# A graph network of 32 small graphs: A's two halves both ahead of the W1 product, and the order of its neighbours

### Which function is being tuned?

```python
h = relu(layernorm(x))                                  # 32 graphs, x 256x256, adj 256x256
x = x + relu(concat(h, adj @ h / deg(adj)) @ Wab.T)     # layer 0: sums R, residual x1
h = relu(layernorm(x))                                  # h2
H = (adj != 0);  Be = 1 / H.sum(axis=1);  Dn = 1 / (H @ adj[0])
A = H @ diag(Be) @ H.T                                  # as the kernel groups it
g = relu(Dn * (A @ h @ W1.T) + b1)                      # hidden: 512 wide
y = Dn * (A @ (layernorm(g) @ W2.T)) + b2 + h           # q = layernorm(g) @ W2.T
x = x + y
```

### Which lines change?

TensorE takes both halves of A of the next graph ahead of `hidden`, and in each half the two matmuls with B's high half ahead of those with its low half; B's low half is counted chunk by chunk, and A's second half now waits for q's first sum by name. ScalarE makes uT's high half ahead of B's low half, adj's high half ahead of the two relus, and Be's high half, which VectorE made. VectorE takes q's two sums ahead of uT's low half, hT's low half between the two `conv1`, and `residual` and A's first low half behind the second `conv1`. GpSimd takes adj's low half ahead of `norm2`.

```diff
@@ -350,7 +350,7 @@
             def B_low_first():
                 pool.wait_ge(Be_lo_ready, 1)
                 pool.tensor_tensor(B_lo[:, :, 0:N], HT[:, :, :].bitcast(F32),
-                                   Be_lo[:, :].unsqueeze(2).to_broadcast([P, NC, N]), ALU.mult).then_inc(B_lo_ready, 1)
+                                   Be_lo[:, :].unsqueeze(2).to_broadcast([P, NC, N]), ALU.mult).then_inc(B_lo_ready, NC)
 
             def q_low(g):
                 for c in range(NC):
@@ -415,10 +415,10 @@
                     q_low(done)
                 if far.exists:
                     rstd_1(far)
+                if ahead.exists:
+                    adj_low(ahead)
                 if first.exists:
                     norm2(first)
-                if ahead.exists:
-                    adj_low(ahead)
                 if first.exists and done.exists:
                     h2_low(first)
                 if b.exists:
@@ -563,6 +563,10 @@
                                        bias=nmean3[:, c:c + 1], accum_out=var3[:, c:c + 1])
                 i.then_inc(var3_ready, 1)
 
+            def Be_high(g):
+                act.wait_ge(Be_ready, g.count(1))
+                act.activation(Be_hi[:, :], Be[:, :], ACT.Copy).then_inc(Be_hi_ready, 1)
+
             def B_high(g):
                 act.wait_ge(Be_ready, g.count(1))
                 if g.plus(-1).exists:
@@ -575,15 +579,15 @@
             def B_low(g):
                 act.wait_ge(Be_lo_ready, g.count(1))
                 for c in range(NC):
-                    i = act.activation(B_lo[:, c, 0:N], HT[:, c, :].bitcast(F32), ACT.Copy, scale=Be_lo[:, c:c + 1])
-                i.then_inc(B_lo_ready, 1)
+                    act.activation(B_lo[:, c, 0:N], HT[:, c, :].bitcast(F32), ACT.Copy,
+                                   scale=Be_lo[:, c:c + 1]).then_inc(B_lo_ready, 1)
 
             def step(b):
                 done, first, ahead = b.plus(-1), b.plus(1), b.plus(2)
+                if b.exists:
+                    uT_high(b)
                 if first.exists and done.exists:
                     B_low(first)
-                if b.exists:
-                    uT_high(b)
                 if done.exists:
                     for c in range(NC):
                         q_high(done, c)
@@ -593,11 +597,11 @@
                     hT_high(ahead)
                 if first.exists:
                     A_high(first, 0)
+                if ahead.exists:
+                    adj_high(ahead)
                 if b.exists:
                     for c in range(NC):
                         relu_g(b, c)
-                if ahead.exists:
-                    adj_high(ahead)
                 if b.exists:
                     gT_high(b, 0)
                 if first.exists:
@@ -613,6 +617,7 @@
                 if first.exists:
                     h2_high(first)
                 if ahead.exists:
+                    Be_high(ahead)
                     V_high(ahead, 1)
                     Q_copy(ahead, 1)
                 if b.exists:
@@ -815,8 +820,8 @@
             def B_low(g):
                 dve.wait_ge(Be_lo_ready, g.count(1))
                 for c in range(NC):
-                    i = dve.tensor_scalar(B_lo[:, c, 0:N], HT[:, c, :].bitcast(F32), Be_lo[:, c:c + 1], None, ALU.mult)
-                i.then_inc(B_lo_ready, 1)
+                    dve.tensor_scalar(B_lo[:, c, 0:N], HT[:, c, :].bitcast(F32), Be_lo[:, c:c + 1], None,
+                                      ALU.mult).then_inc(B_lo_ready, 1)
 
             def gT_low(g, c):
                 low_half(gT_hi_ready, g.count(NC, c + 1), gT_lo[:, c, :, :], ps_gT[c], gT_hi[:, c, :, :], gT_lo_ready)
@@ -840,34 +845,28 @@
                 done, first, ahead, next_ = b.plus(-1), b.plus(1), b.plus(2), b.plus(4)
                 if ahead.exists:
                     centre_xT(ahead)
+                if done.exists:
+                    dve.wait_ge(rstd3_ready, done.count(1))
+                    final_q(done, 0)
+                    final_q(done, 1)
                 if b.exists:
                     uT_low(b)
                 if first.exists:
                     degrees(first)
-                if done.exists:
-                    dve.wait_ge(rstd3_ready, done.count(1))
-                    final_q(done, 0)
-                if first.exists:
                     deg_rec(first)
-                if done.exists:
-                    final_q(done, 1)
-                if first.exists:
                     aggregate(first)
-                    residual(first)
                 if b.exists:
                     dve.wait_ge(Dn_ready, b.count(1))
                     conv1(b, 0)
-                if first.exists:
-                    A_low(first, 0)
+                if ahead.exists:
+                    hT_low(ahead)
                 if b.exists:
                     conv1(b, 1)
                 if first.exists:
+                    residual(first)
                     stats_2(first)
-                if first.exists:
                     dve.wait_ge(stats2_ready, first.count(1))
-                if ahead.exists:
-                    hT_low(ahead)
-                if first.exists:
+                    A_low(first, 0)
                     aggr_2(first)
                 if ahead.exists:
                     H_T(ahead)
@@ -890,7 +889,6 @@
                 if next_.exists:
                     aggr_1(next_)
                 if ahead.exists:
-                    Be_high(ahead)
                     V_low(ahead, 0)
                 if first.exists:
                     D_n(first)
@@ -948,8 +946,8 @@
                 conv1(g0, 0)
                 aggregate(g1)
                 conv1(g0, 1)
+                residual(g1)
                 hT_low(g2)
-                residual(g1)
                 stats_2(g1)
                 H_T(g2)
                 dve.wait_ge(stats2_ready, 2)
@@ -964,7 +962,6 @@
                 h2_low(g1)
                 aggr_1(g4)
                 D_rec(g1)
-                Be_high(g2)
                 V_low(g2, 0)
                 D_n(g1)
                 Be_low(g2)
@@ -993,12 +990,12 @@
                                          in1=y[z2.slot][:, c, :], op0=ALU.mult, op1=ALU.add).then_inc(y_last_done, 1)
 
             def drain():
+                dve.wait_ge(rstd3_ready, z0.count(1))
+                final_q(z0, 0)
+                final_q(z0, 1)
                 uT_low(z1)
                 degrees(z2)
-                dve.wait_ge(rstd3_ready, z0.count(1))
-                final_q(z0, 0)
                 deg_rec(z2)
-                final_q(z0, 1)
                 aggregate(z2)
                 dve.wait_ge(Dn_ready, z1.count(1))
                 conv1(z1, 0)
@@ -1100,14 +1097,20 @@
 
             def A(g, c):
                 if c == 0:
-                    pe.wait_ge(B_lo_ready, g.count(1))
-                    pe.wait_ge(w_lo_ready, g.count(1))
+                    pe.wait_ge(B_hi_ready, g.count(1))
                     if isinstance(g.round, int) and g.off == 1:
                         pe.wait_ge(cb_ready, 1)
-                product(ps_A[c], [
-                    pair for e in range(NC) for pair in (
-                        (HT[:, e, part(c)], B_hi[:, e, :]), (HT[:, e, part(c)], B_lo[:, e, :]))]
-                        ).then_inc(A_ready, 1)
+                if c == 1 and g.plus(-2).exists:
+                    pe.wait_ge(qf_ready, g.plus(-2).count(NC, 1))
+                for e in range(NC):
+                    pe.matmul(ps_A[c][:, 0:N + 2], HT[:, e, part(c)], B_hi[:, e, :], start=e == 0, stop=False)
+                for e in range(NC):
+                    if c == 0:
+                        if e == 0:
+                            pe.wait_ge(w_lo_ready, g.count(1))
+                        pe.wait_ge(B_lo_ready, g.count(NC, e + 1))
+                    i = pe.matmul(ps_A[c][:, 0:N + 2], HT[:, e, part(c)], B_lo[:, e, :], start=False, stop=e == NC - 1)
+                i.then_inc(A_ready, 1)
 
             def hidden(g):
                 pe.wait_ge(uT_lo_ready, g.count(1))
@@ -1185,10 +1188,9 @@
                 if first.exists:
                     R(first)
                     A(first, 0)
+                    A(first, 1)
                 if b.exists:
                     hidden(b)
-                if first.exists:
-                    A(first, 1)
                 if done.exists:
                     y_out(done)
                 if b.exists:
@@ -1220,8 +1222,8 @@
                 uT(z1)
                 R(z2)
                 A(z2, 0)
+                A(z2, 1)
                 hidden(z1)
-                A(z2, 1)
                 pe.wait_ge(conv1_ready, z1.count(NC, 1))
                 pe.wait_ge(x1_ready, z2.count(1))
                 y_half(z0, 0)
```

### What did one profiled run look like?

One profiled execution on the slowest core, in us unless ns is written; L12 is line 12 of the kernel. 1 busy time (PEld: TensorE's weight loads), 2 busy tenths in 40 slices (PEclk: granted clock), 3 DMA queues, 4 the chain that ended last, 5 costly groups with the idle time before them and its releaser, 6 DMA issues.

```text
span 497.7 us, 10964 instructions
## 1 busy us (share of the span) xinstructions
PE 485.7 (98%) x3264; PEld 445.0 (89%) x3264; DVE 427.3 (86%) x1356; ACT 375.8 (76%) x962; POOL 330.4 (66%) x506
## 2 busy tenths in 40 slices
PE   7889999999999999999999999999999999999986
PEld 7778999999999999999999999999999999999975
DVE  3887889988888988888998888898888899887665
ACT  3857788777788777778877778877777887777862
POOL 4695766676766677676677676666777667766633
PEclk9999999999999999999999999999999999999999
DMA  8433543544444445354444445434444445530001
GB/s 273 129 55 43 92 84 87 83 74 77 79 81 89 81 79 79 57 92 88 90 78 74 79 79 80 83 80 80 77 74 83 89 92 77 73 68 31 23 22 42
DMA packets 48725, 39.75 MB, mean 80 GB/s; under 512 B 10816, under 2 KB 48064, under 8 KB 48704
## 3 DMA queue, kind: packets, MB, share of 16 engines
q1 hardware_dynamic: 48704, 39.50, 42.6%
HBM read 31.07 MB, written 8.42 MB: 79 GB/s over the span
## 4 chain that ended last, share of the span: by engine, by line
PE 92%; DVE 3%; ACT 3%; issue 1%; POOL 0%; DVEq 0%; POOLq 0%; ACTq 0%
PE bank L1048 85%; PE bank L1143 5%; PE bank L1071 1%; DVE g L701 1%; ACT B_lo L578 0%; ACT W2g L490 0%; ACT h L551 0%; ACT g L535 0%; DVE x L776 0%; DVE gT_lo L686 0%; DVE zT L737 0%; DVE hT_lo L721 0%; ACT squares L562 0%; ACT uT_hi L523 0%; ACT Q L510 0%
## 5 line engine op out<-in xcount | busy, mean ns | idle before, releaser
L535 ACT ACTIVATE g<-g 128x512 f32<-128x512 f32 x64 | 40.5, 633 | 48.0 <-DVE g L701 42.0
L1048 PE MATMUL bank<-W_hi,gT_hi 128*128 128x256 f32 x256 | 72.4, 283 | 1.0 <-DVE gT_lo L686 1.0
L1048 PE MATMUL bank<-W_lo,gT_hi 128*128 128x256 f32 x256 | 72.4, 283 | 0.0
L1048 PE MATMUL bank<-W_hi,gT_lo 128*128 128x256 f32 x256 | 72.3, 282 | 0.0
L377 POOL TENSOR_TENSOR h_lo<-h,h_hi 128x512 fp32r<-128x512 f32 x29 | 37.6, 1296 | 34.6 <-ACT h_hi L557 34.6
L527 ACT ACTIVATE q_hi<-q 128x256 fp32r<-128x256 f32 x64 | 26.8, 419 | 43.4 <-DVE q L696 38.9
L686 DVE TENSOR_TENSOR uT_lo<-bank,uT_hi 128x512 fp32r<-128x512 f32 x32 | 22.1, 691 | 40.3 <-ACT uT_hi L523 40.3
L1048 PE MATMUL bank<-Wab_hi,hT_hi 128*128 128x512 f32 x128 | 53.7, 420 | 0.8 <-DVE hT_lo L721 0.8
L1048 PE MATMUL bank<-W_hi,uT_hi 128*128 128x512 f32 x128 | 51.7, 404 | 0.5 <-DVE uT_lo L686 0.5
L1048 PEld LDWEIGHTS bank<-W_hi,gT_hi 128*128 128x128 f32 x256 | 48.9, 191 | 2.8 <-issue 1.4
L701 DVE SCALAR_TENSOR_TENSOR g<-bank,Dn,b_bc 128x512 f32<-128x512 f32 x64 | 47.6, 743 | 3.6 <-PE bank L1048 3.6
(11 more groups left out here) (132 smaller groups left out, 1824.3 us busy)
## 6 DMA issues: line engine op xcount, KB each, us to landing
x_s<-x SPq DMA_DIRECT2D x32, 256.0 KB, 10.8
xT_s<-xT SPq DMA_DIRECT2D x32, 256.0 KB
adjT_s<-adjT SPq DMA_DIRECT2D x32, 256.0 KB
out<-y SPq DMA_DIRECT2D x31, 256.0 KB, 2.2
mean_bc<-mean_rows SPq DMA_DIRECT2D x29, 128.0 KB, 4.9
WabT_raw<-WabT SPq DMA_DIRECT2D x2, 256.0 KB, 4.8
W2T_raw<-W2T SPq DMA_DIRECT2D x1, 512.0 KB, 5.9
W1T_raw<-W1T SPq DMA_DIRECT2D x1, 512.0 KB, 6.7
```

What stands on the lines that cost most here:

```text
L535: act.activation(g[:, c, :], g[:, c, :], ACT.Relu, accum_out=gsum[:, c:c + 1]).then_inc(g_ready, 1)
L1048: i = pe.matmul(out_[:, 0:rhs.shape[-1]], lhsT, rhs, start=n == 0, stop=n == len(pairs) - 1)
```

### How long did it take before?

| | |
|---|---|
| time, median of 3 runs | 498.65 us |
| profiled execution, time / span | 499.48 / 497.7 us |
| TensorE busy (matmuls) | 485.7 us, 98% |
| VectorE busy | 427.3 us, 86% |
| ScalarE busy | 375.8 us, 76% |
| GpSimd busy | 330.4 us, 66% |
| granted TensorE clock | 1.0 |
| uT's low half starts, in two steps that follow each other | 249.56 and 264.24 us |
| one of q's sums; D and A's low half; statistics of x1 (two) | 0.47; 0.15 and 0.41; 0.74 us |
| hT's low half; cast of Be's high half on VectorE | 0.69; 1.02 us |
| h2's low half (GpSimd) from, for; next product uT from | 245.30, 1.30; 247.06 us |
| first matmul of QV, start of it and of the next | 255.97, 256.31 us |

### Faster or slower?

The kernel now needs 2.1% more time.

The changed kernel takes 509.34 us (median of 6 runs) against 498.71 us for the kernel before on the same chip; the ratio is 1.0213, with an interval of 1.0173 to 1.0252. Its profiled execution has a span of 507.3 us against 497.7. On the chip of the first four experiments GpSimd waited for late stores of y (one to six times in each profiled launch, up to 8.5 us; not once in the two above) and the kernel before took 514.74 to 539.08 us, so of those four only the steps are read in which nothing from outside waits, at a granted clock of 1.0; the fifth and sixth ran undisturbed on another chip.

What follows compares the result with a forecast made beforehand. The prediction took TensorE to bound the kernel, with at most about 3 us to win from gaps, against a new loop of 0.2 to 0.3 us a step; it took 0.17 us over 28 steps, near 5 us: 503.5 us, range 495.5 to 508.

Steps and rivals of the forecast that it cites:

- TensorE bounds the kernel before, and no matmul goes away: On TensorE: busy for 98% of the span, steps of 14.68 us almost without a gap; only what is left of gaps can be won.
- The small gaps are worth at most 0.1 us a step, about 3 us: On TensorE, such as QV's first matmul (0.34 us to the next start): a win of some 0.1 us a step at most.
- `aggr_2` comes 0.6 us later, since `hidden` starts 0.48 later and `residual` and A's low half stand in front of it: On VectorE: `aggr_2`, at 255.83 before, comes near 256.4; hT's low half (0.6) leaves, `residual` (0.7) and A's low half (0.4) enter.
- h2's low half had 0.46 us to spare and uses it up: Ahead of uT: h2's low half slides with `aggr_2` and uses up its slack of 0.46 us (246.60 to 247.06).
- A new loop over the inverse deviation, q's sums and uT's low half costs 0.2 to 0.3 us a step: `rstd3` ends near 264.3, q's sums precede uT's low half: 265.8 against `hidden` due at 265.54, some 0.2 to 0.3 us a step.
- The sum, 0.17 us for 28 steps, near 5 us: Over the whole run: a loss of 0.17 us over 28 steps, near 5 us, for a time of 503.5 us.
- adj's and Be's halves: Be's high half adds 0.1 us on ScalarE; the cast's freed 1.02 us on VectorE doesn't shorten the wait for `rstd3`.

Runs made afterwards that it cites:

- the first four experiments: The changed kernel with, one each: `residual` back; A's second half back; q's sums back; adj's and Be's halves back: 542.09, 535.82, 524.00, 525.96 us.
- the fifth and sixth: The changed kernel with `residual` back ahead of the first `conv1`, 495.19 us; with A's second half behind `hidden` and q's sums behind uT's low half, 494.61 us.

### Why the prediction had the side right and the size wrong

**The main cause of the measured outcome.** The kernel is slower because the change makes one loop of waits longer than TensorE's work in a step: `hidden`, `conv1`, `residual`, statistics, norm, h2, h2's low half, uT, R, A, `hidden`. A step is the time from one graph to the next. The loop measured 14.25 us before, with 0.43 us to spare in a step of 14.68, and 15.01 us after, which is the new step. A's second half ahead of `hidden` brings 0.48 us, already more than what was to spare, the first matmul after TensorE's stop 0.1, and VectorE's order 0.15. Taking out a term of either engine undoes the loss: with `residual` (0.78 us) put back ahead of the first `conv1` the kernel took 495.19 us, and with A's second half and q's sums put back it took 494.61 us, against 499.19 us for the kernel before on the same chip.

**TensorE bounds the kernel before, and no matmul goes away:** nearly right. No matmul went away, and the steps of 14.54 us in the two kernels that undo the loss bear out that only the small gaps were to be won. But TensorE's own work is thus some 0.15 us shorter than the step of before: that step was set by a loop past TensorE, VectorE from uT's low half to the norm's statistics, GpSimd's norm, and ScalarE from h2 to uT's high half, which ran without slack in 14.68 us and held QV up through hT's low half.

**The small gaps are worth at most 0.1 us a step, about 3 us:** a little low. In the two kernels that undo the loss the median step is 14.54 and 14.53 us where it was 14.69, and the gain was 4.0 and 4.6 us. With `residual` back, the eight transposes in front of QV take 0.79 us to QV's start where they took 0.88, QV's first matmul 0.32 where it took 0.34, and the first one of `hidden` 0.23 where it took 0.27, together the 0.15. Both kernels keep uT's high half ahead of B's low half on ScalarE, which takes 0.80 us out of the loop past TensorE; with `residual` back ScalarE waits 0.34 us for TensorE before uT's high half. That move was not tried by itself. Hence the new order holds a gain, and the loop over h2 alone turned it into a loss.

**`aggr_2` comes 0.6 us later, since `hidden` starts 0.48 later and `residual` and A's low half stand in front of it:** right. `hidden` to `aggr_2` measured 5.60 us, which from the expected start at 250.86 makes 256.46 us; the prediction had 256.4.

**h2's low half had 0.46 us to spare and uses it up:** here is the wait that binds, but the prediction gave it no price. From its own numbers the delay of about 0.57 us exceeds the slack by 0.11 us, and this was then dropped for another loop. The excess measured 0.33 us (15.01 - 14.68): `aggr_2` was later by another 0.06, the end of h2's low half lay 0.05 us ahead of the uT that it releases, and TensorE, once it has to stop, lost another 0.1 at its first matmul (0.22 us to the next start for 0.12). 0.11 + 0.06 + 0.05 + 0.10 = 0.32 of the 0.33.

**A new loop over the inverse deviation, q's sums and uT's low half costs 0.2 to 0.3 us a step:** wrong, the step of the prediction that failed. In the changed kernel uT's low half ends at 254.83, 0.34 us ahead of `hidden` at 255.17. With q's sums put back behind uT's low half the step did not shorten but rose from 15.03 to 15.21 us, since A's second half then waits for the bank that q's first sum must leave. The loop exists: with A's second half alone put back it came to light, with steps of 14.86 us. But it is shorter than the one over h2. The prediction gave the inverse deviation 1.21 us, as in the trace of before; in the changed kernel it took 0.69, and with the instruction in front of it 1.20 us (252.12 to 253.32) for 1.48 (262.11 to 263.59). That is 0.28 us less, about the 0.26 us by which the prediction saw uT's low half come too late. The prediction also held that taking the cast of 1.02 us from VectorE doesn't shorten this way; but with the cast and adj's halves put back, the inverse deviation took 1.19 us again (mean of the 26 long ones of 31).

**The sum, 0.17 us for 28 steps, near 5 us:** too small by half. Measured were 0.33 us a step and 10.6 us in all. The prediction had put the price at 0.2 to 0.3 us a step and then taken less than its lower bound, with no row for it. That the side came out right is in part luck, as the loop that was priced isn't the one that binds.

**adj's and Be's halves:** the prediction gave Be's 0.1 us on ScalarE and no gain on VectorE. Put back, all three together, they left the step at 15.05 us.

### What carries over to other kernels?

In a software pipeline, write down each loop that returns to the same instruction one step later, also those past the busiest engine, and compare its length with the step (98% of the span busy did not show here that TensorE alone set it): work moved into a loop is free until the slack (here 0.43 us) is gone, and from there each tenth of a microsecond is paid in every step. Before a product is put ahead of another on the bounding engine, look whether the one that it delays feeds such a loop. An operation that nobody waits for at once, as `residual` here, belongs in front of a wait, not behind it: the same 0.78 us cost nothing in one place, and in the other, with A's second half also in the loop, made the difference between 509 and 495 us.

### What did the runs show of the hardware that was not expected?

A tiny instruction of VectorE or GpSimd can last several times as long when the other engine works beside it. VectorE and GpSimd in the kernel before, at Be's cast:

```profile
260.28 1.02 DVE L810 CAST Be_hi<-Be 128x2 fp32r<-128x2 f32 x1
```

```profile
259.97 1.29 POOL L377 TENSOR_TENSOR h_lo<-h,h_hi 128x512 fp32r<-128x512 f32 x1 [1.18 <-ACT h_hi L557]
```

and in the changed kernel, where the cast has gone to ScalarE:

```profile
250.56 0.65 DVE L721 SCALAR_TENSOR_TENSOR Dn<-D,Drec 128x2 f32<-128x2 f32 x1
```

```profile
249.90 1.30 POOL L377 TENSOR_TENSOR h_lo<-h,h_hi 128x512 fp32r<-128x512 f32 x1 [2.44 <-ACT h_hi L557]
```

The cast ends at 261.30 and GpSimd's subtraction at 261.26; Dn ends at 251.21 and the subtraction at 251.20. VectorE's instruction ends as GpSimd's does, in all 27 such steps of the kernel before within 0.02 to 0.03 us: so the 1.02 us of the cast reads as mostly a wait, and when the cast left, Dn, 0.15 us before, took over 0.5 us of it. With the cast put back, Dn was down to 0.15 again and the cast had a median of 1.03 us. Not every instruction is stretched: a reciprocal that starts at 260.05, beside the same subtraction, took 0.17 us. The same the other way round may lie behind the 1.21 and 0.69 us of GpSimd's inverse deviation: the long ones run beside VectorE's subtraction of the means (262.35 for 0.70 us, the inverse from 262.38), and the short ones start after its end. In the kernel before, the 27 that start beside it took 1.10 to 1.22 us and the other four 0.69. That was read from the traces and not tried by itself. The Trainium skill, "GPSIMD Engine Reference", Specifications, says that GpSimd shares its SBUF interfaces with VectorE and contends with VectorE's instructions that run in a 2-port performance mode or have two SBUF inputs. The trace agrees for Dn, which has two such inputs (0.65 us for 0.15); the cast has one, and no run here shows in which mode it ran.
